# Rotary tables of tiles 2 to 9 made behind tile 0's rotation, those of tiles 10 to 31 in smaller portions

## What was changed

The seven VectorE operations and the three of ScalarE for tiles 2 to 9 move from ahead of tile 0's rotation (its first use of the projections) to behind tile 0's last sums (VectorE) and behind the move of its norms `rqT` (ScalarE). Parts of tiles 10 to 31 take four iterations instead of three: VectorE does three, three and one operations at the places `table(0)` to `table(2)`; ScalarE's Abs is split off as `sizes` and stands near the end of the third iteration, its two Sin are `waves`, at the old place in the fourth. Twelve iterations are unrolled instead of nine. SyncE's code is the same but for the number EVERY.

```diff
@@ -115,14 +115,20 @@
             self.reduce_step(dve, k, step)
 
     def sines(self, act, k):
-        part = self.parts[k]
-        n = part.stop - part.start
+        self.sizes(act, k)
+        self.waves(act, k)
+
+    def sizes(self, act, k):
+        n = self.parts[k].stop - self.parts[k].start
+        act.wait_ge(self.reduced, k + 1)
+        act.activation(self.turns[:, 0:n, :], self.angle[:, 0:n, :], ACT.Abs).then_inc(self.made, 1)
+
+    def waves(self, act, k):
+        n = self.parts[k].stop - self.parts[k].start
         y, r = self.angle[:, 0:n, :], self.turns[:, 0:n, :]
-        act.wait_ge(self.reduced, k + 1)
         if k:
 
             act.wait_ge(self.stored, 16 * k)
-        act.activation(r, y, ACT.Abs).then_inc(self.made, 1)
         act.activation(self.table[:, 0:n, 1, :], y, ACT.Sin).then_inc(self.made, 1)
         act.wait_ge(self.made, 3 * k + 1)
         act.activation(self.table[:, 0:n, 0, :], r, ACT.Sin, bias=self.half_pi[:, :], scale=-1.0).then_inc(self.made, 1)
@@ -317,7 +323,7 @@
         rope = RopeTables(nc, ctx, NT, rope_dram)
         split = WeightSplit(nc, ctx, "split_a", weights + later, 6)
         K, QK, QKV, ALL = 1, 5, 6, 10
-        EVERY = 3
+        EVERY = 4
         TABLED = EVERY * (len(rope.parts) - 2)
         kv_out = sem("kv_out")
         block = ctx.enter_context(nc.Block())
@@ -948,7 +954,6 @@
                     sum_squares(t, 0)
                 if p is not None:
                     table(2)
-                    table(3)
                     low_out(p, 3)
 
             rope.prepare(dve)
@@ -958,9 +963,7 @@
             standard_x(0)
             split.low_scaled(dve, K, 2)
             low_x(0)
-            split.low_scaled(dve, 2, 3)
-            rope.reduce(dve, 1)
-            split.low_scaled(dve, 3, QKV)
+            split.low_scaled(dve, 2, QKV)
             rotate(0, "k0")
             rotate(0, "k1")
             rotate(0, "q2")
@@ -969,12 +972,13 @@
             rotate(0, "q1")
             sum_squares(0, 1)
             sum_squares(0, 0)
+            rope.reduce(dve, 1)
             split.low_scaled(dve, QKV, ALL)
             dve.wait_ge(ac_const, 2)
             iteration(1, 0, None)
             for c in range(TABLED):
                 part = c // EVERY + 2
-                iteration(c + 2, c + 1, c, part if c % EVERY < 2 and part < len(rope.parts) else None, 4 * (c % EVERY))
+                iteration(c + 2, c + 1, c, part if c % EVERY < 3 and part < len(rope.parts) else None, 3 * (c % EVERY))
             with dve.Fori(TABLED, NT - 2) as c:
                 iteration(c + 2, c + 1, c)
             iteration(None, NT - 1, NT - 2)
@@ -1072,7 +1076,7 @@
                 act.wait_ge(pe_gate, last(1, c, 1))
                 act.activation(ynT[:, :], turnA[:, 0:D], ACT.Copy).then_inc(ac_yT, 1)
 
-            def iteration(t, p, c, part=None):
+            def iteration(t, p, c, part=None, turns=None):
                 if t is not None:
                     high_context(t)
                 if p is not None:
@@ -1083,7 +1087,7 @@
                     exponentials(p, 1)
                     turned_P(p, 0)
                 if part is not None:
-                    rope.sines(act, part)
+                    rope.waves(act, part)
                 if t is not None:
                     squares(t, "k0")
                 if p is not None:
@@ -1119,6 +1123,8 @@
                     turned(t, "tk1")
                 if p is not None:
                     turned_out(p, 3)
+                if turns is not None:
+                    rope.sizes(act, turns)
                 if t is not None:
                     moved_rq(t)
                     values(t, 0)
@@ -1130,7 +1136,6 @@
             split.high_only(act, K, 2)
             high_x(0)
             split.high_only(act, 2, QKV)
-            rope.sines(act, 1)
             squares(0, "k0")
             squares(0, "k1")
             squares(0, "q2")
@@ -1148,6 +1153,7 @@
             values(0, 1)
             split.high_only(act, ALL - 2, ALL)
             moved_rq(0)
+            rope.sines(act, 1)
             act.wait_ge(const_in, 16 * 9)
             act.activation(tgate[:, :], gate[:, 0:1], ACT.Tanh).then_inc(ac_const, 1)
             act.wait_ge(ac_const, 1)
@@ -1156,7 +1162,8 @@
             iteration(1, 0, None)
             for c in range(TABLED):
                 part = c // EVERY + 2
-                iteration(c + 2, c + 1, c, part if c % EVERY == 2 and part < len(rope.parts) else None)
+                iteration(c + 2, c + 1, c, part if c % EVERY == 3 and part < len(rope.parts) else None,
+                          part if c % EVERY == 2 and part < len(rope.parts) else None)
             with act.Fori(TABLED, NT - 2) as c:
                 iteration(c + 2, c + 1, c)
             iteration(None, NT - 1, NT - 2)
```

## The computation

```python
q = _rms_norm((draft_hidden @ Wq.T).reshape(bsz, draft_len, H, HD), q_norm_w)
k = _rms_norm((kv_in @ Wk.T).reshape(bsz, total_len, KVH, HD), k_norm_w)
inv_freq = 1.0 / THETA ** (jnp.arange(0, HD, 2) / HD)
freqs = pos[:, None, :, None] * inv_freq
emb = jnp.concatenate((freqs, freqs), axis=-1)
q = q * jnp.cos(emb) + _rotate_half(q) * jnp.sin(emb)      # the same for k
probs = jax.nn.softmax(jnp.einsum('bhqd,bhkd->bhqk', q, k) * SCALE, axis=-1)
```

## The kernel as it stood

| what | value |
|---|---|
| median of 3 runs (lowest, highest) | 1763.15 us (1762.4, 1765.23) |
| the profiled execution: its time, its span | 1763.41 us, 1761.6 us |
| busy share of the span: TensorE, VectorE, ScalarE, GpSimd | 94%, 71%, 61%, 52% |
| first and last maximum of the scores (start of a softmax) | 56.0 us, 950.6 us |
| VectorE's seven operations for tiles 2 to 9 | 18.47 to 25.57 us (on 128x1024: 1.2 us a product or three-operand step, 0.69 us a scalar step) |
| ScalarE's Abs and two Sin for tiles 2 to 9 | 1.06, 1.04 and 1.13 us, from 25.69 us |
| table load of ScalarE's functions | 1.28 us each |
| GpSimd's six table products of tile 0 | 25.00 to 30.97 us, the rotation of k0 from 31.07 us |
| GpSimd's six table products of tile 1 | 56.91 to 59.4 us, then the low half of its context, 0.67 us |

### Profiler output for the unedited kernel

How to read it: one execution, slowest core, us unless ns; L and a number is a source line. 1 busy time by engine, 2 the same in 40 slices (tenths; PEclk the granted TensorE clock), 3 DMA queues, 4 the chain that set the end, 5 groups by cost and what they waited for, 6 DMA issues and landing times. The chain is left out here.

```text
span 1761.6 us, 45504 instructions
## 1 busy us (share of the span) xinstructions
PE 1657.5 (94%) x13650; PEld 1233.2 (70%) x13650; DVE 1254.4 (71%) x2638; ACT 1078.1 (61%) x3183; POOL 912.1 (52%) x1272
## 2 busy tenths in 40 slices
PE   3899999999999999999997889999999699999799
PEld 1577777777777777777776446666666588888477
DVE  6687878787877778787876755444444588887766
ACT  4677777876777777776776543333332476777343
POOL 4677777676767676676762022222220476675100
PEclk8899999999999999999999899999999799999899
DMA  5010202020111101010130541111111111111011
GB/s 189 15 40 20 63 20 63 20 57 19 39 28 30 35 23 39 19 39 19 39 100 7 185 126 60 59 58 59 59 58 43 55 56 53 45 54 31 1 37 60
DMA packets 108658, 88.98 MB, mean 51 GB/s; under 512 B 48128, under 2 KB 99008, under 8 KB 108576
## 3 DMA queue, kind: packets, MB, share of 16 engines
q1 hardware_dynamic: 102096, 70.20, 13.5%
q0 software_dynamic: 6480, 17.70, 3.4%
HBM read 61.77 MB, written 26.08 MB: 50 GB/s over the span
## 5 line engine op out<-in xcount | busy, mean ns | idle before, releaser
L1052 ACT ACTIVATE score<-score,nb,rqT 128x128 f32<-128x128 f32 x512 | 223.8, 447 | 1.3 <-DVE nb L850 1.3
L564 PE MATMUL proj<-shared_hi,kv_hi 128*128 128x512 f16 x512 | 196.6, 384 | 16.4 <-DVE shared_lo L182 7.5
L564 PE MATMUL proj<-shared_lo,kv_hi 128*128 128x512 f16 x512 | 196.4, 384 | 0.0
L564 PE MATMUL proj<-shared_hi,kv_lo 128*128 128x512 f16 x512 | 196.2, 383 | 0.0
L1467 POOL DMA_INDIRECT e_rows<-y,index x67 | 63.3, 945 | 244.8 <-PE e_turn_x L1497 244.8
L463 POOL TENSOR_TENSOR q<-q 128x512 f32<-128x512 f32 x128 | 159.0, 1275 | 19.4 <-DVE q L828 19.4
L867 DVE TENSOR_TENSOR attnT_lo<-outp,attnT_hi 128x512 f16<-128x512 f32 x128 | 87.9, 686 | 93.8 <-ACT attnT_hi L1066 93.8
L1573 ACT ACTIVATE e_iThi<-e_turn_i 128x512 f16<-128x512 f32 x71 | 42.4, 597 | 165.2 <-PE e_turn_i L1505 165.2
L679 PE MATMUL outp<-shared_hi,attnT_hi 128*128 128x256 f16 x512 | 140.0, 273 | 1.5 <-DVE attnT_lo L867 1.4
L679 PE MATMUL outp<-shared_lo,attnT_hi 128*128 128x256 f16 x512 | 139.7, 273 | 0.0
L679 PE MATMUL outp<-shared_hi,attnT_lo 128*128 128x256 f16 x512 | 139.7, 273 | 0.0
(11 more groups left out here) (327 smaller groups left out, 5158.1 us busy)
## 6 DMA issues: line engine op xcount, KB each, us to landing
sorted<-e_result SPq DMA_DIRECT2D x71, 128.0 KB, 1.7
raw<-rope_tables SPq DMA_DIRECT2D x192, 32.0 KB, 2.0
split_b_stage<-in_e_w SPq DMA_DIRECT2D x10, 512.0 KB, 4.8
xt<-in_x SPq DMA_DIRECT2D x32, 128.0 KB, 2.3
ctx<-in_ctxT SPq DMA_DIRECT2D x32, 128.0 KB, 2.2
xres<-in_x SPq DMA_DIRECT2D x32, 128.0 KB, 2.1
y<-yn SPq DMA_DIRECT2D x32, 128.0 KB, 1.8
split_b_stage<-in_e_wo SPq DMA_DIRECT2D x8, 512.0 KB, 3.7
```

The costliest lines, as they stand in the source:

```text
L564: i = pe.matmul(out, left(c, a), right(c, b), start=(n == 0), stop=(n == len(steps) - 1))
L1052: i = act.activation(part, part, ACT.Exp, bias=nb[:, w % 2, m:m + 1], scale=rqT[:, w // 2, pair:pair + 1], accum_out=es[:, w % 2, m:m + 1])
```

## Forecast, written ahead of the run

The prediction took TensorE to set the attention stage's pace once the pipeline is full, and a chain of waits to bound the first two tiles. Plus 10 us at the start, minus 4 in the iterations: 1769 us, range 1762 to 1775.

## On the chip

Run time stayed within half a per cent, up by 0.41%.

| what | before | after |
|---|---|---|
| median (lowest, highest), 5 runs each | 1763.15 us (1761.52, 1765.23) | 1771.75 us (1770.55, 1772.81) |
| ratio after to before, 95% interval | | 1.0041 (1.0031 to 1.0052) |
| span of the profiled execution | 1761.6 us | 1769.9 us |
| busy share of TensorE, VectorE, ScalarE, GpSimd | 94%, 71%, 61%, 52% | 94%, 71%, 61%, 51% |
| start of tile 2's normalisation on VectorE | 84.93 us | 96.15 us (+11.22) |

The change made the kernel slower by 8.6 us in the medians, by 8.3 us in the profiled spans. The shares of busy time hardly tell; the starts of the tiles do. All of the loss is there at tile 2, before 100 us; 3.5 us come back in the iterations with tables; from tile 15 on every iteration takes 28.24 us in both kernels.

What follows compares the result with a forecast made beforehand.

Steps and rivals of the forecast that it cites:

- plus 10 us at the start: Start, tile 1: k0's projection, held up by late table loads, begins near 71 us instead of 60.62, plus 10 us.
- minus 4 in the iterations with tables: Iterations with tables: one ScalarE operation moved away and one VectorE operation fewer per group of four give back perhaps 4 us.
- GpSimd's six table products of tile 0 get about 3 us faster: Start, tile 0: with VectorE idle, products that took 1.43 us each take about 3 us less, ending tile 0 earlier.
- The store leaves near 53.5 us: SyncE at the start: store waits for the sines, leaving near 53.5 us instead of 28.76; tile 1's last table load at 65.
- TensorE has no idle time behind it to win it back: After the start: TensorE cannot recover the plus 10 us; in iterations with tables it stood 1.93 us of 33 idle.
- most of the iterations' loss goes with ScalarE's part: Iterations with tables: most of TensorE's 1.93 us idle and its fewer matmuls, 221 against 239, goes with ScalarE's burst.
- The strongest way to the other side: Whole kernel: smaller groups hide altogether behind TensorE, giving back some 12 us, and the start costs only 8: 1759 us.

## Looking back

### Why the prediction was right, and where it was mis-sized

The prediction was 1769 us (1762 to 1775), slower with a chance of 0.68; measured were 1771.75 us, 8.6 us slower. Its sum was plus 10 us at the start and minus 4 in the iterations with tables; measured were plus 11.2 and minus 3.5.

The main cause: SyncE's program is one queue in order, and the store of the tables of tiles 2 to 9 stands in it ahead of tile 1's loads. The change makes these tables 25.6 us later (the store at 54.40 us instead of 28.76), so tile 1's loads are 25.2 us later, and tile 1's first projection 10.16 us later (70.78 us instead of 60.62). With tile 1's loads moved ahead of that store, and nothing else, the changed kernel took 1761.47 us, 2.8 us less than the kernel before beside it (1764.23), and the projection began at 61.20 us; with the store held back to 54.09 us in the kernel before, and no computation moved, it took 1774.59 us, 10.4 us more, and the projection began at 70.47 us. The Trainium skill, in "DMA: Bandwidth & Descriptors", section "Anatomy of one DMA — SWDGE (gpsimd) path", says that the engines which move the data don't wait on semaphores; the issuing sequencer does, ahead of the dispatch. The trace agrees: in the changed kernel SyncE issued nothing between its last weight loads, out by 26.2 us, and the store at 54.40 us, which went out when the tables' last operation was done (54.37 us).

Point by point:

- *GpSimd's six table products of tile 0 get about 3 us faster when VectorE is idle beside them, so tile 0 ends 3 us earlier.* Right for the products: 0.46 us each instead of up to 1.43, and the rotation began at 27.84 us instead of 31.07. The Trainium skill, in "SBUF — State Buffer", section "SBUF: two separate sides", says that VectorE and GpSimd share a pair of ports as an exclusive lock, also for a VectorE operation with two inputs from SBUF. The trace agrees: before, beside three VectorE operations of 1.42 us, each product took 1.43 us, one for one. But of the 3.2 us only 2.1 were left when ScalarE moved tile 0's norms (51.27 us instead of 53.34), and that step took all 3. Some 0.9 us went on TensorE: tile 0's next three projections took 6.25 us (from 30.57 us) instead of 5.31 (from 33.79 us), with eleven matmuls at 1.2 GHz instead of seven, so VectorE's third rotation of a query head group came 2.28 us earlier. GpSimd's last power of these norms was slower as well, 2.62 us beside the angle operations instead of 1.64; but it ended at 49.36 us, and ScalarE made the move without a wait, right behind its own earlier work.
- *The store leaves near 53.5 us, tile 1's last table load is issued near 65 us, k0's projection begins near 71 us.* Right: 54.40, 65.43 and 70.78 us. That the last agrees to 0.2 us is in part luck: the store came 0.9 us later than forecast, and the way from it to the projection took 16.4 us, not 17.5.
- *This is plus 10 us.* Mis-sized by 1.2: tile 2 was 11.22 us behind. Of that 10.16 us are the projection's start. The other 1.06 us were not in the sum. TensorE had been idle for 13.9, 3.0 and 2.3 us ahead of the projection, with little work between, instead of 6.8 and 1.4 us, and its first 18 matmuls of 128x512 ran in a stretch with a mean granted clock of 0.58 of full speed instead of 0.70. Thirteen of them went at the lower of the clock's two levels, 1.2 GHz (0.43 us from start to start), instead of eight; the rest at 2.4 GHz (0.22 us).
- *TensorE has no idle time behind it to win it back.* Right: with the start's part of the change alone, tile 2 was 11.67 us behind and tile 31 11.68 us; that kernel took 1775.57 us.
- *The smaller portions give back perhaps 4 us.* Right in size, 3.5 us: what the iterations with tables took beyond plain ones went from 8.2 to 4.7 us. With the smaller portions alone the kernel took 1760.01 us instead of 1764.23. The prediction gives no working for the 4, so that it lies so near is in part luck. That most of the iterations' loss goes with ScalarE's part was right as well (6.4 of 8.2 us); but the win came in about equal parts from VectorE's operations, which no longer show in groups of three (1.9 us), and from ScalarE's (6.4 to 4.9 us). In the first iteration with four of VectorE's operations TensorE had waited 0.64 us for a power that GpSimd made in 2.62 us beside them; with three the power took 1.65 us.
- *The strongest way to the other side: the smaller groups hide altogether and give back some 12 us, and the start costs only 8.* It did not happen: two Sin with their two table loads of 1.28 us still stand in one iteration, which is 1.2 to 1.3 us longer than a plain one each time. Nor were there 12 us to win, but 8.2.

Terms: 11.2 - 3.5 = 7.7 us at tile 31, 8.3 us in the profiled span; the 0.6 us behind it were not followed up. Behind the attention layer single profiles differ by more than that: with tile 1's loads moved ahead, tile 31 was 2.6 us earlier than before, and the profiled span 5.0 us shorter.

### What to carry to other kernels

Before computation is moved later, look at what stands behind its result in the order of the queue that stores it: here a store that takes 0.4 us to issue, and now waited 25.6 us longer for its data, held up the loads of the next tile, which had nothing to do with it. An engine freed early (VectorE at the start) helps only if the end of the chain is reached earlier; here tile 0's norms came 2.1 us earlier, and tile 1's loads 25.2 us later. And when two independent parts go into one change, time them apart: one of these was worth minus 3.5 us and the other plus 11.

### What the runs showed of the hardware

Issuing is not free: between the store at 54.40 us and the end of tile 1's last table load at 66.04 us SyncE issued 19 transfers, 11.6 us, 0.61 us each in the mean, while VectorE, ScalarE and GpSimd waited for them. Six small constants alone took 4.5 us of it.
